# Loads placed at other steps between the DMA transposes of a 16-head attention, with a new interleaving of the engines' work

**Trace summary.** How to read it: one execution, slowest core, us unless ns; L and a number is a source line. 1 busy time by engine, 2 the same in 40 slices (tenths; PEclk the granted TensorE clock), 3 DMA queues, 4 the chain that set the end, 5 groups by cost and what they waited for, 6 DMA issues and landing times.

```text
span 502.5 us, 8796 instructions
## 1 busy us (share of the span) xinstructions
PE 470.4 (94%) x3205; PEld 312.5 (62%) x3205; DVE 344.1 (68%) x846; ACT 271.9 (54%) x601; POOL 130.0 (26%) x107
## 2 busy tenths in 40 slices
PE   9999999999998899899999999999787999999992
PEld 7666665466664555456545587777666778774551
DVE  4574447995456957476478688987788988774335
ACT  3868852836932247980268358897974554312101
POOL 2850631300002000356036851133402022110003
PEclk9999999999999999999999999999999999999998
DMA  9993773000000100277459842679599855992001
GB/s 291 301 282 71 157 137 83 1 0 3 1 0 2 31 0 2 56 128 146 132 157 159 147 168 43 136 145 163 115 241 252 191 130 116 341 358 108 1 2 42
DMA packets 113068, 60.80 MB, mean 121 GB/s; under 512 B 86401, under 2 KB 108929, under 8 KB 113025
## 3 DMA queue, kind: packets, MB, share of 16 engines
q1 hardware_dynamic: 112592, 59.51, 49.1%
q10 hardware_dynamic: 432, 0.73, 0.5%
HBM read 38.73 MB, written 0.52 MB: 78 GB/s over the span
## 4 chain that ended last, share of the span: by engine, by line
PE 56%; DVE 18%; ACT 11%; DMA 10%; issue 4%; POOL 1%; SPq 0%; DVEq 0%; ACTq 0%; POOLq 0%
PE ps L701 11%; PE ps L735 8%; DMA qtl<-ctx_tr 7%; PE ps L737 4%; PE ps L1065 3%; PE ps L1094 3%; PE ps L718 3%; ACT ctx_tr L1302 2%; PE ps L840 2%; PE ps L858 2%; PE ps L526 2%; ACT arena L1231 2%; PE ps L624 1%; DMA pt<-arena 1%; PE ps L675 1%
## 5 line engine op out<-in xcount | busy, mean ns | idle before, releaser
L701 PE MATMUL ps<-ctx_tr,qtl 128*128 128x512 f16 x384 | 90.0, 379 | 0.0
L1246 ACT ACTIVATE arena<-ps 128x512 f32<-128x512 f32 x64 | 37.8, 595 | 53.5 <-PE ps L701 51.3
L701 PEld LDWEIGHTS ps<-ctx_tr,qtl 128*128 128x128 f16 x384 | 36.7, 98 | 41.6 <-issue 3.4
L735 PE MATMUL ps<-ctx_nat,pt 128*128 128x512 f16 x152 | 52.0, 379 | 0.5 <-DMA pt<-arena 0.5
L858 PE MATMUL ps<-arena,ctx_tr 128*128 128x256 f16 x384 | 47.4, 273 | 2.1 <-DVE ctx_tr L1957 1.8
L1463 POOL TENSOR_TENSOR rstd<-mv,small 128x2 f32<-128x2 f32 x13 | 9.1, 703 | 152.3 <-DVE mv L1615 149.0
L1501 POOL TENSOR_TENSOR arena<-arena 128x512 f16<-128x512 f32 x32 | 38.4, 1207 | 38.4 <-DVE arena L1793 38.4
L1231 ACT ACTIVATE arena<-arena,small 128x512 f32<-128x512 f32 x64 | 45.4, 714 | 3.5 <-DVE small L1779 3.3
L1770 DVE TENSOR_REDUCE mx<-arena 128x1 f32<-128x512 f32 x64 | 40.8, 678 | 4.9 <-ACT arena L1246 4.7
L858 PEld LDWEIGHTS ps<-arena,ctx_tr 128*128 128x128 f16 x384 | 36.7, 98 | 9.6 <-DVE ctx_tr L1957 3.8
L737 PE MATMUL ps<-ctx_nat,pt 128*128 128x256 f16 x152 | 41.4, 273 | 0.0
(11 more groups left out here) (353 smaller groups left out, 979.6 us busy)
## 6 DMA issues: line engine op xcount, KB each, us to landing
ctx_nat<-in_w_e SPq DMA_DIRECT2D x16, 512.0 KB, 5.6
ctx_tr<-in_w_e SPq DMA_DIRECT2D x6, 1024.0 KB, 12.3
work<-in_ctx SPq DMA_DIRECT2D x8, 512.0 KB, 6.4
ctx_tr<-in_ctx SPq DMA_DIRECT2D x8, 512.0 KB, 8.5
work<-in_w_vo SPq DMA_DIRECT2D x8, 512.0 KB, 4.7
ctx_nat<-in_w_l SPq DMA_DIRECT2D x4, 512.0 KB, 4.4
arena<-in_w_e SPq DMA_DIRECT2D x2, 1024.0 KB, 6.9
wts<-in_rows SPq DMA_DIRECT2D x2, 512.0 KB, 4.9
```

The lines of the kernel that those rows point to most:

```text
L701: mm = pe.matmul(ps[:, n % 2, :], qtl[:, qh, d, u * P:(u + 1) * P], CT[:, t0:t0 + KT, kh, d, :], start=(i == 0 and d == 0), stop=(i == 2 a ...
L735: pe.matmul(ps[:, acc, :], pt[:, 0, i * P:(i + 1) * P], CN[:, t].rearrange("p h d -> p (h d)"), start=(c == 0 and i == 0), stop=False, ski ...
L1246: act.activation(S[:, n % SRING, :], ps[:, n % 2, :], ACT.Copy).then_inc(s("score_copied"), 1)
```

**Starting point.**

| what | value |
|---|---|
| median of 3 runs | 504.21 us (503.96 to 507.07) |
| the profiled execution | 504.4 us, span 502.5 us |
| TensorE matmul busy | 470.4 us, 94% of the span |
| VectorE busy | 344.1 us, 68% |
| ScalarE busy | 271.9 us, 54% |
| GpSimd busy | 130.0 us, 26% |
| mean granted TensorE clock | 0.995 of full speed |
| DMA of the whole span | 60.80 MB, mean 121 GB/s |
| TensorE busy from 350 to 360 us | 7.35 of 10 us |
| TensorE busy from 380 to 390 us | 7.47 of 10 us |
| TensorE busy from 450 to 502.5 us | 42.73 of 52.5 us |

**Reference program.**

```python
def _L1_attn_ref(x, Q, K, VO):                     # 16 heads, rank 64
    xq = jnp.einsum('btd,hrd->bthr', x, Q)
    xk = jnp.einsum('bud,hrd->buhr', x, K)
    scores = jnp.einsum('bthr,buhr->bthu', xq, xk) / sqrt(dim)
    attn = jax.nn.softmax(scores, axis=3)
    return jnp.einsum('bthu,bud,hde->bte', attn, x, VO)

def _moe(x, wg, w1, b1, w2, b2):                   # 8 experts, 64 slots each, inner width 1024
    ...
    h = jnp.einsum('ecd,edf->ecf', disp, w1) + b1[:, None, :]
    y = (jnp.einsum('ecf,efd->ecd', h, w2) + b2[:, None, :]).reshape(E * cap, D)
    ...

x = x + _L0_xattn_ref(...)    # attention over the context
x = x + _L0_attn_ref(...)     # linear attention, 64 heads
x = x + _L0_ffn_ref(...)
x = x + _L1_xattn_ref(...)    # attention over the context
x = x + _L1_attn_ref(_layernorm(x, axis=-1), L1_attn_Q, L1_attn_K, L1_attn_VO)
x = x + _L1_ffn_ref(...)      # 4-head attention, then _moe
```

**Patch.**

- The 8 copies of `b_e2`, and `w_gate` and `b_e1`, are issued before step 0 rather than at steps 17 to 20.
- The two loads of `rows6` stand at steps 19 and 20 (before: 18 and 19), that of `consts6` at step 18 (before: 17).
- Half an expert of `w_e1` was loaded at each of the steps 19 to 26 (experts 0 to 3). Now there is one at each of the steps 22, 24, 26 and 28 (experts 0 and 1); experts 2 and 3 follow the last transpose.
- `w_e2` of experts 6 and 7 is loaded after that of the others, and waits for the end of the stage.
- The order strings of TensorE, ScalarE and VectorE are new from the start to the end; that of GpSimd is the same.

```diff
-ROWS_AT, W1_AT = 18, 19
+ROWS_AT, W1_AT = 19, (22, 24, 26, 28)
...
 MERGED = (
-    "P 2S P 4S P 3S P 3S P 3S P 3S P S 2x 13S T x 3S x 2T 7S T 8V T 2V T 4V 4S V 2S V 2T 12V T x 4V 2T 6V T 2V T 3V T "
+    "P 2S P 4S P 3S P 4S P 2S P 3S P 3S x 14S 2T S x 2S x S T 5V 2S 2T S 2V x 2V 6S 2V x 2T 12V 2T 6V T 7V 2T 6V T 2V "
...
             for e in range(4, 6):
                 load_w1(e, 0)
                 load_w1(e, 1)
+            for dst, src in ((wgt, w_gate), (b1c, b_e1)):
+                sp.dma_start(dst, src).then_inc(s("w6_in"), 16)
+            for e in range(E6):
+                sp.dma_start(b2r[64 * (e % 2):64 * (e % 2) + 64, e // 2, :], b_e2[e].partition_broadcast(64)).then_inc(s("w6_in"), 16)
...
                 if i == WEIGHTS6_AT + 1:
-                    for dst, src in ((w6o, w_out), (wgt, w_gate), (b1c, b_e1)):
-                        sp.dma_start(dst, src).then_inc(s("w6_in"), 16)
-                for e in range(E6):
-                    if i == WEIGHTS6_AT + 2 + e // 3:
-                        sp.dma_start(b2r[64 * (e % 2):64 * (e % 2) + 64, e // 2, :], b_e2[e].partition_broadcast(64)).then_inc(s("w6_in"), 16)
+                    sp.dma_start(w6o, w_out).then_inc(s("w6_in"), 16)
...
-                if W1_AT <= i < W1_AT + 8:
-                    load_w1((i - W1_AT) // 2, (i - W1_AT) % 2)
+                if i in W1_AT:
+                    load_w1(W1_AT.index(i) // 2, W1_AT.index(i) % 2)
...
-            sp.wait_ge(s("l_vo"), 2 * H5 - 4)
-            load_w2(6)
-            load_w2(7)
+            for e in range(2, 4):
+                load_w1(e, 0)
+                load_w1(e, 1)
             sp.wait_ge(s("l_pv"), 2 * H5)
             for e in range(4):
                 load_w2(e)
             sp.wait_ge(s("l_vo"), 2 * H5)
-            for e in range(4, 6):
+            for e in range(4, 8):
                 load_w2(e)
```

**After the run.** Change in run time: -1.3%.

The kernel with the change takes 497.9 us (median of 4 runs, 497.82 to 500.02), against 504.48 us (503.96 to 507.07, 4 runs) before. The ratio is 0.9868 (95% interval 0.9839 to 0.9897), so it is 1.3% faster. The profiled execution has a span of 495.9 us, 6.6 us less than the 502.5 us of before. It lies outside the predicted range, on the fast side.

A forecast was written before the change was run, and what follows sets the result against it. The prediction took TensorE to bound the kernel almost everywhere. It gained 3.1 us from earlier transposes and took off 1.5 us for the new order: 504.2 - 1.6 = 502.6 us, range 499.6 to 506.2.

The forecast's parts named there:

- What bounds the stage: Almost everywhere, TensorE sets the end, busy for 470.4 of 502.5 us; little beyond its idle time can be won.
- The term for the loads: 16-head attention: transposes land earlier without bias copies and with expert loads halved and spread; 1.9 + 1.2 = 3.1 us gained.
- the 1.5 us that were taken off for the new order: Same loop: vector and scalar engines have their own work, and the new order moves other waits in; 1.5 us lost.
- the waits for the transposes, 5.6 us: 16-head attention, about 300 to 420 us: TensorE waits for DMA transposes to land, 5.6 us in all, longest 1.9 us.
- the two that were used: TensorE's transpose waits in the 16-head attention: 4.8 us in 5 waits for one buffer pair, 0.8 us for the other.
- The feared case: Three engines, from the first microsecond: in-order queues turn misplaced pieces into waits; 5 us added, about 508 us.
- Expert weights in time: Experts start at 455 us: later weights should still be in time, the first pairs' first-layer weights in by then.

**Why the prediction was wrong.**

**What bounds the stage was right.** The prediction said that TensorE bounds the stage and that only its idle time can be won. The busy time of the stage is 126.5 us before and 126.2 us after; the time outside it fell from 11.5 to 5.0 us. That is the main cause of the measured gain: 6.8 us of the stage, of which 6.5 us are idle time of TensorE that went away. The parts outside the stage changed by +0.3 us ahead of it and -0.1 us behind it.

**The term for the loads had about the right size, in part by luck.** The sum had 3.1 us for transposes that land earlier once the bias copies and half of the expert loads are gone from between them. With the new places of the loads and the old order, the stage was 3.4 us shorter (138.0 to 134.6 us). But TensorE's waits for transposes fell by only 1.8 us in it (5.6 to 3.8 us); another 1.5 us came off its waits for VectorE's low half of a step's product (3.4 to 1.9 us), which the sum did not have. The mechanism was seen: before, a transpose behind three bias copies, a row load and an expert load landed in 8.05 us; after, the one of the same step, behind one row load, was there within 4.0 us. With only the ten small loads put back between the transposes, that transpose took 5.62 us and the stage grew by 2.0 us; with the expert loads put back instead, it took 5.64 us and the stage grew by 0.8 us. The difference is the clock: TensorE's idle time grew by 0.6 us and by 0.8 us, and behind the longer wait of the first (2.65 us, against 1.72 us) the granted clock fell to 0.50. So neither group is shown to matter more by its own delay. The small copies carry 64 KB or less each, but SyncE takes 0.4 to 0.6 us to issue one, as for a 512 KB load, and three of them and a row load stood on the chain that ended last with 2.4 us. The Trainium skill, "DMA: Bandwidth & Descriptors", "Issuing engines are not separate DMA queues", calls the time to initiate a DMA usually small relative to the DMA itself. For one copy the trace agrees (0.60 us of issue, 3.2 us in the median to landing); several in a row ahead of a transpose add up.

**The step that failed is the 1.5 us that were taken off for the new order.** The prediction counted the new interleaving as a loss, and the waits for the transposes, 5.6 us, as all that could be won. The order was worth a gain: with the loads at their new places, the new order took the stage from 134.6 to 131.4 us (131.2 in the kernel after), 3.2 us. What it removes is seen best with the loads left at their old places: the 3.4 us of waiting for VectorE's low halves (line 1957) went to nothing, and the waits for transposes stayed (5.6 and 5.8 us). These rows stood in the list of waits of before, between the two that were used. With the loads moved as well, the order took another 1.6 us off the waits for transposes (3.8 to 2.2 us) and 1.3 us off those for the low halves (1.9 to 0.6 us), so part of what looked like the loads' share needs the order too. With 3.4 + 3.2 in place of 3.1 - 1.5 the sum would have been 6.6 us, and the time 504.2 - 6.6 = 497.6 us.

**The two parts are no sum in the clock's time.** The new order with the old places of the loads took 505.2 us, level with before, although it had 3.8 us less idle time in the stage. TensorE then waited 2.7 us at once for one late transpose, most likely because it had less other work in front of it, and behind this wait the granted clock was 0.50 for some microseconds, 1.7 us of work lost. Before, no single wait for a transpose was over 1.9 us, and the clock stayed at 1.00 in the stage. The pair belongs together.

**The feared case is real, but is not this one.** The prediction's way to a slower end was that in-order queues turn misplaced pieces into waits, for 5 us. TensorE's new order of the stage with the old ones of ScalarE and VectorE took 524.5 us, so such a mistake costs more than was feared. The three new strings fit one another: together, with the same loads, they took 497.9 us. The new order ahead of the stage gives nothing: with the old one there, the kernel took 498.35 us, and the stage began at 288.9 us rather than 289.8 us.

**Expert weights in time: right.** The experts' first layer (line 1065) begins at 448.6 us after and at 455.2 us before, the dispatch ahead of it (line 1022) at 444.9 and 451.5 us, and TensorE's waits of the whole span name no load of weights in either kernel.

What stays open: behind the stage, the same work was 74.9 us long in two of the changed kernels and 75.0 us before, but 76.1 to 76.9 us in five others. These five are the ones whose granted clock fell during the last attention, some 15 to 19 us behind the end of the stage (the lowest mean over 5 us was 0.50 to 0.77); in the other three it stayed at 1.00 there. What sets whether it falls there was not found. One kernel alone varies too: 19 runs of the kernel before went from 501.9 us at a mean clock of 0.996 to 508.1 us at 0.986, so a tail seen in one profile is not a property of its kernel. For the expert loads between the transposes this means that 2.9 us are measured in the timed medians (500.79 against 497.9 us), that the stage explains 0.8 us of them, and that in the profile another 1.5 us go with such a fall. Why the same early order reaches the stage at 289.8 us in one profile and at 291.0 us in another was not followed up. Which of ScalarE's and VectorE's new orders matters more was not tried. Put back one group at a time, the loads lengthened the stage by 2.0 and 0.8 us, but all loads at their old places under the new order by 4.5 us (131.2 to 135.7). The other 1.7 us belong to the two groups together or to the loads of `rows6` and `consts6`, which the change moved by one step; neither was tried alone, and nor was the later place of `w_e2`.

**What to carry to other kernels.**

Before an order is judged, list all waits of the bounding engine in the stage, not only those of the resource that the change names: their sum (11.2 us here) is what loads and order together can win, and length minus busy time checks it. Loads between DMAs that the bounding engine waits for cost twice, by the time to issue them and by the later landing: ten of at most 64 KB cost this stage as much idle time as four of 512 KB (0.6 and 0.8 us), so small ones are not free and belong where that engine has nothing urgent to issue. Move loads and refit all engines' orders together, and time neither half as if it stood for the whole: TensorE's new order among old ones cost 22.5 us here, and the order without its loads brought nothing.

**What was not expected of the hardware.**

The granted TensorE clock fell for short times in a program whose TensorE is 94% busy, and not only behind a wait of 2.7 us. In the kernel with the new loads and the old order it also fell in the last attention. Busy time by stretches of that run (columns as above):

```profile
438.00:440.00 2.00, 1.88 (x17) 1.76 (x16) 1.86 (x8) 0.00 (x0) 0.00 (x0) 1.00 1.09 352
440.00:441.00 1.00, 0.86 (x5) 0.52 (x4) 0.14 (x2) 0.72 (x2) 0.00 (x0) 0.92 1.10 347
441.00:442.00 1.00, 1.00 (x3) 0.73 (x3) 0.00 (x0) 0.00 (x0) 0.00 (x0) 0.50 1.11 351
```

and of the kernel before, doing the same work 4 us later:

```profile
442.00:444.00 2.00, 1.88 (x17) 1.70 (x16) 1.86 (x7) 0.00 (x0) 0.00 (x0) 1.00 1.09 353
444.00:445.00 1.00, 0.86 (x6) 0.56 (x5) 0.07 (x1) 0.72 (x2) 0.00 (x0) 1.00 1.10 348
445.00:446.00 1.00, 1.00 (x6) 0.89 (x5) 0.21 (x1) 0.00 (x0) 0.00 (x0) 1.00 1.10 347
```

In the first two stretches TensorE is busy for the same time to 0.01 us (1.88 and 0.86 us; the second, with 0.92, already holds the start of the fall), and yet one run goes on at half clock and the other at full. The eight fp32 matmuls of the next line took 3.66 us rather than 1.99 us, which is the 1.6 us by which that run's tail is longer. A change can so give 3.4 us in its own stage and show 2.3 us in the span, through a clock that falls in a stretch whose TensorE work it left as it was.
